# A post-norm attention and expert layer on one core: shared stage, block gates, last norms and first loads rearranged

**Profile.** How to read it: one execution, slowest core, us unless ns; L and a number is a source line. 1 busy time by engine, 2 the same in 40 slices (tenths; PEclk the granted TensorE clock), 3 DMA queues, 4 the chain that set the end, 5 groups by cost and what they waited for, 6 DMA issues and landing times.

```text
span 1116.6 us, 17506 instructions
## 1 busy us (share of the span) xinstructions
PE 1064.9 (95%) x5689; PEld 931.4 (83%) x5689; DVE 451.7 (40%) x987; ACT 384.1 (34%) x713; POOL 574.1 (51%) x567
## 2 busy tenths in 40 slices
PE   7999999999999999999899999999999999999990
PEld 6888888888888887777689999999999999999980
DVE  5355334336643346843333323333232333222235
ACT  4234322234432224222133333333333333333335
POOL 4120400022021025177899959967398894688671
PEclk9999999999999999999899999999999999999995
DMA  6200365620024995178866696655355664699977
GB/s 209 93 22 1 104 226 188 223 89 10 1 87 164 339 328 153 39 263 289 292 186 184 167 240 177 181 145 163 116 171 179 180 171 131 138 221 222 203 141 208
DMA packets 90722, 185.41 MB, mean 166 GB/s; under 512 B 12433, under 2 KB 41105, under 8 KB 89489
## 3 DMA queue, kind: packets, MB, share of 16 engines
q10 hardware_dynamic: 26400, 87.69, 23.4%
q1 hardware_dynamic: 47600, 58.59, 18.6%
q0 software_dynamic: 16640, 38.02, 15.2%
HBM read 136.03 MB, written 89.98 MB: 202 GB/s over the span
## 4 chain that ended last, share of the span: by engine, by line
PE 82%; issue 7%; DVE 4%; DMA 3%; POOL 3%; ACT 1%; ACTq 0%; SPq 0%; DVEq 0%; POOLq 0%
PE ps L1267 74%; PE ps L1608 3%; PE ps L1623 2%; DMA raw<-in_L_ffn_w_shared_dram 1%; PE ps L1399 1%; POOL acc L489 1%; POOL R L468 1%; DVE bst L1253 1%; POOL R L466 1%; DMA acc<-_attn_hidden_states_dram 1%; PE ps L1273 1%; PE ps L1433 1%; DMA expert_rows_dram<-scratch 0%; DVE R L905 0%; DVE scratch L1181 0%
## 5 line engine op out<-in xcount | busy, mean ns | idle before, releaser
L1267 PE MATMUL ps<-R 128*128 (+2 forms) x4683 | 1008.1, 369 | 15.1 <-DVE R L905 13.4
L1267 PEld LDWEIGHTS ps<-R 128*128 128x128 f32 (+1 forms) x4683 | 819.5, 189 | 132.4 <-issue 18.9
L905 DVE TENSOR_TENSOR R<-ps,R 128x512 fp32r<-128x512 f32 (+1 forms) x282 | 182.0, 651 | 423.2 <-ACT R L849 257.0
L505 POOL TENSOR_TENSOR R<-raw,R 128x352 fp32r<-128x352 f32 (+2 forms) x165 | 171.3, 1038 | 12.9
L503 POOL TENSOR_TENSOR R<-raw,ones 128x352 fp32r<-128x352 f32 (+2 forms) x165 | 139.6, 846 | 73.7 <-PE ps L1267 62.7
L466 POOL TENSOR_TENSOR R<-raw,ones 128x512 fp32r<-128x512 f32 x27 | 31.1, 1152 | 266.7 <-PE ps L1267 214.7
L578 POOL DMA_INDIRECT acc<-expert_rows_dram,pos x64 | 98.7, 1543 | 19.8 <-issue 18.3
L587 ACT ACTIVATE R<-ps 128x512 fp32r<-128x512 f32 x124 | 70.4, 596 | 95.2 <-PE ps L1433 46.2
L830 ACT ACTIVATE R<-ps 128x512 fp32r<-128x512 f32 x79 | 47.4, 600 | 152.0 <-PE ps L1608 143.2
L859 ACT ACTIVATE scratch<-ps,small 128x512 f32<-128x512 f32 x79 | 54.5, 689 | 100.7 <-PE ps L1267 78.7
L545 POOL DMA_INDIRECT sorted_tokens_dram<-acc,pos x64 | 64.9, 1014 | 41.9 <-DVE pos L1158 22.7
(11 more groups left out here) (138 smaller groups left out, 503.0 us busy)
## 6 DMA issues: line engine op xcount, KB each, us to landing
raw<-in_L_ffn_w_routed_dram SPq DMA_DIRECT2D x128, 176.0 KB, 2.7
R<-sorted_tokens_dram ACTq DMA_DIRECT2D x79, 260.0 KB, 3.2
sorted_tokens_dram<-_attn_hidden_states_dram ACTq DMA_DIRECT2D x5, 4095.0 KB, 15.0
expert_rows_dram<-scratch ACTq DMA_DIRECT2D x79, 256.0 KB, 4.0
raw<-in_L_ffn_w_routed_dram SPq DMA_DIRECT2D x32, 256.0 KB, 2.7
acc<-_attn_hidden_states_dram SPq DMA_DIRECT2D x24, 256.0 KB, 4.3
raw<-in_L_attn_c_attn_w_dram SPq DMA_DIRECT2D x18, 256.0 KB, 6.2
acc<-shared_rows_dram POOLq DMA_DIRECT2D x16, 256.0 KB, 13.5
```

The lines of the kernel that those rows point to most:

```text
L505: nc.gpsimd.tensor_tensor(lo, src, hi.bitcast(f32), ALU.subtract).then_inc(fw_lo, 1)
L905: nc.vector.tensor_tensor(dst, src, hi.bitcast(f32), ALU.subtract).then_inc(done, 1)
L1267: ins = nc.tensor.matmul(dst, lhs(a), rhs(b_), start=first and i == 0, stop=last and i == 2)
```

**Old kernel.**

| what | before |
|---|---|
| time, median of 3 runs (range) | 1117.59 us (1115.64 to 1118.3) |
| profiled execution: its time, its span | 1118.34 us, 1116.6 us |
| busy PE / VectorE / ScalarE / GpSimd | 95% / 40% / 34% / 51% of the span |
| first product of projections begins | 10.32 us |
| waits of PE from the shared stage to the second block, each before the time given | 2.27 us (459.03), 2.53 us (479.48), 1.72 us (518.60), 5.39 us (551.92), 1.79 us (560.05) |
| scatter of token rows on GpSimd | 467.77 to 551.9 us |
| last matmul ends; last ScalarE norm ends | 1088.23 us; 1114.14 us |

**Task.**

```python
x = _layernorm(x + attention(x))      # 2 x 1024 tokens of 512; Q, K, V, a "cam" bias, softmax, projection
# feed-forward, then the second layernorm
logits  = einsum('ed,btd->bte', gate_w, x)            # 16 experts
scores  = sigmoid(logits) + gate_b
weights, indices = top_k(scores, 4)
weights = weights / weights.sum(-1, keepdims=True)
shared_out = silu(x @ w1_shared) * (x @ w3_shared) @ w2_shared
h1 = einsum('btd,edc->btec', x, w1_routed)            # computed for the chosen experts only
h2 = einsum('btd,edc->btec', x, w3_routed)
experts_out = einsum('btec,ecd->bted', silu(h1 * h2), w2_routed)
routed_out  = einsum('bted,bte->btd', experts_out, router_probs)
x = _layernorm(x + shared_out + routed_out)
```

**Patch.** Token tile 2 and the first piece of weights are loaded by ScalarE's queue instead of SyncE's, and TensorE transposes the identity 8 times ahead of the first token tiles and 12 times behind them. VectorE multiplies, splits and evacuates the shared expert's units at other places in its order; the ranks of the routing come one product later; a sixth staging buffer takes shared rows. `block_x(0)` comes ahead of the last `down`, and the evacuation of the last four tiles behind the preparation of block 0. A block of the first eight waits only for the scatters of those choices that can hold its expert (the numbers come from a table that VectorE now also writes). A choice's gathers wait for the stores of the sorted rows up to the last block of the last expert that it can hold, no longer for a count of copied blocks. ScalarE no longer waits for the last stores ahead of the norm, and the norm goes in groups of 2, 4, 4, 4 and 2 tiles. The diff is cut to its core.

```diff
+    EARLY = 8
+    Y_AT = MAXB + 1 + NE
+    SC_AT = Y_AT + 2 * TOPK
+    TAB_N = SC_AT + EARLY * (TOPK - 1)
...
-        STAGED = [0, 4, 0, 4, 0, 1, 4, 0, 0, 1, 2, 4, 0, 1, 2, 3]
+        STAGED = [0, 4, 5, 0, 1, 4, 5, 0, 0, 1, 2, 4, 0, 1, 2, 3]
...
                 return small[:, :, 0:D // 2]
+            if STAGED[t] == 5:
+                return crow[:, :].rearrange("p (h n) -> p h n", h=2)
...
+        sc_need = crow[:, 0:EARLY * (TOPK - 1)].rearrange("p (k b) -> p k b", b=EARLY)
+        y_cnt = crow[0:1, 32:32 + 2 * TOPK].rearrange("p (s k) -> p s k", s=2)
+        y_cmp = small[0:1, 1, 0:TOPK * (MAXB + 1)].rearrange("p (k j) -> p k j", k=TOPK)
...
-        E0_AT = {1: [0], 2: [1], 3: [2], 4: [3], 5: [4], 6: [5], 7: [6], 8: [7], 9: [8, 9], 10: [10]}
...
-        NORM_PAIRS = [(t, t + 1) for t in range(0, TILES, 2)]
+        E0_AT = {2: [0], 3: [1], 4: [2], 5: [3], 6: [4], 7: [5], 8: [6, 7], 9: [8], 10: [9, 10]}
...
+        NORM_GROUPS = [(0, 2), (2, 6), (6, 10), (10, 14), (14, 16)]
...
             load_x(0, 0)
             load_x(0, 1)
-            load_raw(0)
-            for t in range(2, TPB):
-                load_x(0, t)
+            load_x(0, 3)
             sp.dma_start(bcol[:, :], bqkv, allow_slow_non_contiguous=True).then_inc(bias_ld, 16)
             load_raw(1)
             for t in range(TPB, TB):
...
+            for k in range(TOPK):
+
+                nc.gpsimd.dma_start(lw[0:1, k:k + 1], cam_w0.rearrange("(a n) -> a n", a=1)).then_inc(sc_st[k], 16)
+            for k in range(TOPK):
+                pool.wait_ge(sc_st[k], 16)
             pool.wait_ge(xs_init, 16 * INIT_COPIES)
             pool.wait_ge(x1_ok, TB + TB // 2)
             pool.wait_ge(x1a_ok, TB // 2)
                 split_expert(e)
                 if e == NWS:
...
-                    for s in range(5):
+                    for s in range(6):
                         pool.wait_ge(sh_st[s], 16 * STAGED.count(s))
                     for k in range(TOPK):
-                        pool.wait_ge(sc_st[k], 16 * TILES)
+                        pool.wait_ge(sc_st[k], 16 * TILES + 16)
                     for t in range(TILES):
...
-                e = NE - TOPK + k
-                last = pool.value_load(tab[0:1, MAXB + 1 + e:MAXB + 2 + e], min_val=1, max_val=MAXB + 1)
-                pool.wait_ge(y_cp, last + 1)
+                stored = [pool.value_load(tab[0:1, at:at + 1], min_val=16, max_val=16 * (MAXB // 2 + 1))
+                          for at in (Y_AT + k, Y_AT + TOPK + k)]
+                pool.wait_ge(y_st[0], stored[0])
+                pool.wait_ge(y_st[1], stored[1])
                 nc.gpsimd.tensor_tensor(lw[:, 0:1], ones[:, :], ones[:, :], ALU.mult).then_inc(y_in, 1)
...
+            act.dma_start(acc[:, 2, :], x_tiles[2]).then_inc(x_ld[2], 16)
+            act.dma_start(tiled(raw[:, 0, :]), wqkv[:, :, D:D + P]).then_inc(raw_ld[0], 16)
             act.wait_ge(pad_ok, 1)
...
             shared_silu(9)
-            shared_hi(8)
-            shared_hi(9)
-            shared_silu(10)
-            shared_hi(10)
-            shared_store(2)
-            shared_silu(11)
-            shared_hi(11)
...
             def load_block(b):
-                if b < TOPK:
-                    act.wait_ge(sc_st[b], 16 * TILES)
-                else:
+                if b == 0:
+                    act.wait_ge(tab_ok, 1)
+                    act.wait_ge(sc_st[0], 16 * TILES + 16)
+                if 0 < b < EARLY:
...
+                    landed = [act.value_load(tab[0:1, SC_AT + EARLY * k + b:SC_AT + EARLY * k + b + 1], min_val=16,
+                                             max_val=16 * TILES + 16) for k in range(min(b, TOPK - 1))]
+                    for k, r in enumerate(landed):
+                        act.wait_ge(sc_st[k + 1], r)
+                        nc.scalar.activation(gate[:, TOPK * b + k:TOPK * b + k + 1], ones[:, :], ACT.Copy).then_inc(warm_ok, 1)
+                elif b == EARLY:
+                    for k in range(1, TOPK):
+                        act.wait_ge(sc_st[k], 16 * TILES + 16)
+                if b >= 4:
                     act.wait_ge(w_ok, b - 3)
...
                 act.wait_ge(xr_ps, b + 1)
-                act.wait_ge(*((u3_mm, b) if b else (o_mm, SHU)))
+                act.wait_ge(*((u3_mm, b) if b else (o_mm, SHU - 1)))
                 nc.scalar.activation(RXT[:, 0], tiled(bank(2)), ACT.Copy).then_inc(xr_hi, 1)
...
-            act.wait_ge(tab_ok, 1)
+            shared_hi(8)
+            shared_hi(9)
             load_block(0)
+            shared_silu(10)
+            shared_hi(10)
+            shared_store(2)
             load_block(1)
-            shared_store(NBLK - 1)
+            shared_silu(11)
+            shared_hi(11)
+            block_x_hi(0)
             act.wait_ge(ys_init, 16 * (TOPK + 1))
-            load_block(2)
-            block_x_hi(0)
             for b in range(MAXB + 1):
...
                     block_h1(b)
+                if b == 0:
+                    shared_store(NBLK - 1)
+                    load_block(2)
                 if b:
...
                     block_store(b - 1)
-            for b in range(MAXB - 2, MAXB):
-                act.wait_ge(y_st[b % 2], 16 * (b // 2 + 1))
-            nc.scalar.activation(warm[:, :], ones[:, :], ACT.Copy).then_inc(y_cp, 2)
...
-            for n, pair in enumerate(NORM_PAIRS):
-                tiles = slice(pair[0], pair[-1] + 1)
+            nc.scalar.activation(warm[:, :], ones[:, :], ACT.Sqrt).then_inc(warm_ok, 1)
...
+            for n, (t0, t1) in enumerate(NORM_GROUPS):
                 act.wait_ge(ve_ok, BATCH + n + 1)
-                nc.scalar.activation(rstd[:, 1, tiles], rstd[:, 0, tiles], ACT.Sqrt).then_inc(sq_ok, 1)
+                nc.scalar.activation(rstd[:, 1, t0:t1], rstd[:, 0, t0:t1], ACT.Sqrt).then_inc(sq_ok, 1)
                 act.wait_ge(nm_ok, BATCH + n + 1)
-                for t in pair:
+                for t in range(t0, t1):
                     nc.scalar.activation(acc[:, t, :], acc[:, t, :], ACT.Identity, bias=rstd[:, 0, t:t + 1],
                                          scale=rstd[:, 2, t:t + 1]).then_inc(out_ok, 1)
+            for s in range(2):
+                act.wait_ge(y_st[s], 16 * ((MAXB + 1 - s) // 2))
...
                                                     ALU.mult, ALU.add))
+                shared_mul(3)
+                shared_mul(4)
                 eq = eqs.rearrange("p (t k e) -> p t k e", t=TPB, k=TOPK)
...
                     if nb == 0:
-                        shared_mul(3)
+                        shared_lo(1)
+                    if nb == 1:
+                        shared_mul(5)
+                    if nb == 3:
+                        shared_lo(2)
                 link(nc.vector.tensor_tensor(cum_in, cum_ex, nblk, ALU.add))
...
                 link(nc.vector.tensor_scalar(block_e, block_e, float(NE - 1), None, ALU.min))
-                nc.vector.tensor_copy(tab[0:1, 0:MAXB + 1], block_e[0:1, :]).then_inc(tab_ok, 1)
+                nc.vector.tensor_copy(tab[0:1, 0:MAXB + 1], block_e[0:1, :])
+                late = sc_need[0:1, :, :]
+                for k in range(1, TOPK):
...
+                    last = nc.vector.tensor_scalar(late[:, k - 1, :], block_e[0:1, 0:EARLY], float(k), 16.0 * TILES,
+                                                   ALU.is_ge, ALU.mult)
+                link(last)
+                nc.vector.tensor_scalar(tab[0:1, SC_AT:TAB_N].rearrange("p (k b) -> p k b", k=TOPK - 1), late, 16.0, None, ALU.add)
+                upto = [1, TOPK, MAXB + 1]
...
+                link(nc.vector.tensor_tensor(y_cmp, cum_in[0:1, NE - TOPK:NE].unsqueeze(2).to_broadcast(upto),
+                                             iota_b[0:1, :].unsqueeze(1).to_broadcast(upto), ALU.is_ge))
+                link(nc.vector.tensor_reduce(y_cnt, y_cmp.rearrange("p k (j s) -> p s k j", s=2), AX.X, ALU.add))
+                nc.vector.tensor_scalar(tab[0:1, Y_AT:Y_AT + TOPK], y_cnt[:, 1, :], 16.0, None, ALU.mult)
+                nc.vector.tensor_scalar(tab[0:1, Y_AT + TOPK:SC_AT], y_cnt[:, 0, :], -1.0, 16.0, ALU.add, ALU.mult).then_inc(tab_ok, 1)
                 nc.vector.memset(z[0][:, HID:HPAD], 0.0)
...
             router_choice(2)
+            shared_mul(0)
             router_choice(3)
-            shared_mul(0)
+            shared_lo(0)
             shared_mul(1)
             shared_mul(2)
-            shared_lo(0)
             dispatch()
-            shared_mul(4)
-            shared_lo(1)
-            shared_mul(5)
-            shared_lo(2)
             shared_lo(3)
...
             shared_lo(11)
-            evacuate(3)
...
             block_weight(0)
+            evacuate(NBLK - 1)
             for b in range(MAXB + 1):
...
-            for n, pair in enumerate(NORM_PAIRS):
-                for t in pair:
+            def out_stats(t0, t1):
+                for t in range(t0, t1):
                     dve.wait_ge(g_ld[t], 16 * (TOPK + 1))
```

(40 more changed lines are left out.)

**Effect.** The edit saved 1.2% of the run time.

The changed kernel took 1104.37 us (median of 4 runs, 1103.82 to 1105.06) against 1117.72 us (1115.64 to 1118.3): ratio 0.9884, 95% interval 0.9867 to 0.9901, 13.3 us less. The profiled execution took 1104.29 us with a span of 1102.4 us, 14.2 us less than before.

A forecast was written before the change was run, and what follows sets the result against it. TensorE was taken to bound the kernel from first product to last block, followed by a 28 us tail of stores and norms. Terms 2.5 + 11 - 1 + 6.5 = 19 us gave 1098.5 us, range 1092 to 1107 us.

The forecast's parts named there:

- The start: At TensorE's first products, loads on two queues and a TensorE already at work should bring about 2.5 us.
- The waits of the shared stage: TensorE's waits for low parts, mask and evacuation, mostly between the shared stage and block 0: 11 us off.
- The reading of the gates: Reading the gates on ScalarE during block 1 may return about 1 us of the gain.
- The tail: Behind the last block, ScalarE's wait for stores, fewer norm hand-overs and earlier gathers together give 6.5 us.
- The strongest way to the other side: VectorE's longer routing delays the scatter, gates hold first blocks, expert 1's weights come late: 1122 us; slower by over 0.3%: 0.02.

**Why the prediction was right in direction and range, and 6 us too low.**

The forecast was 1098.5 us (1092 to 1107), the measured time 1104.37 us. The main cause of the gain is that TensorE no longer waits between the router's ranks and block 0: the way from the router's last logits to the transposes of block 1's rows became 17.97 us shorter. The main cause of its being smaller than forecast is that ScalarE now reads the gates' numbers from the table in the first blocks, which makes TensorE wait there: with constants in place of these reads the kernel took 1094.94 us, ratio 0.9782 instead of 0.9884, 11.4 us less.

- **The start, 2.5 us forecast: 2.52 us in the profiled run, in part by luck, and not for both reasons.** It was put down to loads on two queues and to TensorE being at work. Five further runs with the same start gained 1.1 to 1.7 us at the same place. Without the turns of the identity, but with the two queues, the second group of products began at 16.09 us, as before the change (16.16 us), instead of 13.75 us (14.58 to 15.20 us in the five). Hardly anything was left for the two queues.
- **The waits of the shared stage, 11 us forecast: they went as forecast, but the term was too small, 18.0 us up to block 1, and the longest wait went mostly for another reason.** The four waits ahead of block 0 (2.27, 2.53, 1.72 and 5.39 us, 11.9 us together) are all gone; the first three were not put back one by one. The forecast had the last down, whose 12 products take some 2.9 us, hide most of the 5.39 us. With block 0's transposes put back behind it, only 1.80 us ahead of block 0 and 0.48 us ahead of that down came back. The other part, some 3 us, went with ScalarE's order: before, four shared stores and a load, 3.1 us of issuing, stood ahead of its copy of block 0's rows, and now none does. This is read from the traces and was not tried alone. The remaining 6.1 us of the 18.0 us were not in the sum, and 5.5 us of them are speed: TensorE had been slow behind three of these waits. Before, 66 products behind the 2.27 us wait took 16.82 us and 156 behind the 2.53 us wait took 37.40 us, where the changed kernel makes 315 without a gap in 71.70 us, 0.228 us each; that is 1.8 and 1.9 us too much. The first 24 of block 0 behind the 5.39 us wait took 5.91 us, against 4.10 us in a run in which they followed a short one. The granted clock was 0.76, 0.77 and 0.67 in these stretches, mixes of the full 2.4 GHz and the half. The Trainium skill, page "TensorE: Matmul & The Clock Gate", section "What's actually happening", has the throttled clock as the default that activity releases. These rows agree in that the clock was below full only in or behind idle time.
- **The reading of the gates, 1 us forecast: this is the step that failed; it cost 8.55 us in the trace and 9.4 to 11.4 us of the time.** A load with three gates holds ScalarE's queue 2.11 us, with constants 0.63 us, so a read costs about 0.5 us ((2.11 - 0.63)/3). Four such loads stand in block 1 ahead of the copies that block 2 needs, where TensorE leaves ScalarE no such slack. TensorE waited 5.61 us, and its next 21 products took 6.81 us instead of 4.26 us, at a granted clock of 0.59. None of these gates held anything back: the first eight blocks all belong to expert 0, and the numbers read were all satisfied at once. The stretch over blocks 1 and 2 became 13.25 us longer than before; 8.55 us of it went with the reads in the trace of the kernel with constants. The other 4.7 us stayed there, as a wait of 3.81 us ahead of block 1, against 1.79 us before the change, and as slow products behind it (12 in 3.88 us instead of 2.18 us). In the changed kernel this wait is 4.68 us: ScalarE issues four stores of shared rows until the transposes of block 1's rows are done, and only then reads the table twice, in 2.3 us, ahead of the copy of these rows. With the stores moved behind block 0's silu the wait was 1.79 us, and 12 products behind it still took 3.67 us.
- **The tail, 6.5 us forecast: 7.44 us, but one reason was idle.** The forecast named the wait for the last stores, fewer hand-overs and earlier gathers. With the gathers' old wait alone put back, the ratio was 0.9883 against 0.9884: no loss that can be seen. With the old norms alone put back, the tail grew by 4.6 us (25.5 against 20.9 us): about 2.8 us for eight pairs instead of five groups (18.1 against 15.3 us from the first norm to the last) and 1.8 us for the wait. The same wait had been 4.93 us before, when gathers were still being issued beside the last store, and was 2.09 us here, when they were not. Earlier gathers and no wait at all thus remove the same 2.9 us, and the second makes the first needless.
- **The strongest way to the other side did not come.** The forecast feared a late scatter that holds the first blocks. The scatter was issued by 550.02 us, before the change by 551.9 us, and neither the gates nor the weights of expert 1 stopped TensorE for want of data; the gates cost by being read.

The profiled sums, with minus for a gain: -2.52 - 17.97 + 13.25 + 0.48 - 7.44 = -14.20 us. The forecast sum of 19 us lacked some 7 us of gain in the shared stage and some 12 us of loss in the first blocks. That the time still fell inside the range is partly luck, as the two errors offset each other.

**What to carry to other kernels.**

In this kernel a wait on a number from a table cost the engine that reads it about half a microsecond per read, and ahead of block 1 over one, even when it was satisfied at once. So count the reads and put them where that engine idles, not between two copies that TensorE waits for. When a wait of TensorE is priced, look at the products behind it too: in the shared stage and the first blocks, waits of 2.27 to 6.32 us cost between a quarter and four fifths of their length again, while of the shorter ones some cost their length alone and one of 1.79 us another 1.5 us. Of two repairs to the same delay, take one away by itself before both are counted.

**What was not expected of the hardware.**

- A slow stretch does not follow each wait alike. Behind a wait of 1.80 us 24 products took 4.10 us, as quick as elsewhere. Behind one of 1.79 us, in the run with the shared stores moved, 12 products took 3.67 us instead of 2.16 us.
- At the start the products ran slowly without a sign in the granted clock. Without the turns 12 products took 4.50 us in a stretch with a granted clock of 1.00; with them they took 2.97 us, also at 1.00. In the changed kernel the first eight turns of the identity took 1.97 us and the twelve later ones 1.47 us, all at 1.00. There the duration of a product tells more than the clock column.
- The same wait need not cost the same in each run. Ahead of the last nine products TensorE waits 2.17 to 2.19 us in all eight profiled runs; the nine took 2.33 or 2.34 us in three of them, the kernel before among these, and 3.34 to 3.85 us in the five others, the changed kernel (3.34 us) among these.
- A store of 256 KB that had to land ahead of the norms held ScalarE 4.93 us while gathers ran beside it and 2.09 us when they had been issued earlier.
